# Two-layer graph network: the second layer's accumulating scatter replaced by plain scatters, a read-back and sums by products

### What is the reference?

```python
h = relu(layernorm(x))
x = x + gat(h)                       # layer one: attention over each destination's edges, then ELU
h = relu(layernorm(x))
alpha = concat(h[src], h[dst]) @ weight          # layer two, weight is 256 x 128
alpha = edge_weight * alpha
sums = segment_sum(alpha, src, 12500)
counts = segment_sum(ones, src, 12500)
out = x + sums / max(counts, 1) + bias
```

### What was edited?

The scatter no longer adds. Each edge gets its own row in one of three tables (98, 62 and 36 groups of edges). A table is ordered by blocks of 128 sources, each block padded to pairs of 128 rows. The place of an edge in its table is counted during layer one for the first table, and during layer two for the others: for each block a comparison over the table's edges, a running sum and a predicated copy. A scattered row holds the 128 weighted features, a one, the edge's weight and the source's number within its block. Unused rows are cleared in layer one. While the second table is being written the first is read back, 1024 rows at a time; a mask of sources is compared on VectorE, a product on TensorE sums each pair of 128 rows, and VectorE adds the sum to the block that owns the pair, found by a register load. The third table is read after the last scatter. The four tables of before, their clearing and their reading in the last stage are gone.

```diff
-NACC = 4
-RW = D + 2
+RW = D + 3
+RS = D + 2
+SCAT = (98, 62, 36)
+BACK = (124, 88, 64)
...
+        def rank_bin(dve, r, n, semaphore, turn):
+            lo, hi = SA[r] * GT, (SA[r] + SCAT[r]) * GT
+            dve.tensor_scalar(member[:, 0:hi - lo], bins[:, lo:hi], iota[:, bass.ds(n, 1)], None,
+                              ALU.is_equal).then_inc(semaphore, 1)
+            hold(dve, semaphore, turn * 3 + (COUNTED + 1))
+            dve.tensor_tensor_scan(running[:, 0:hi - lo], member[:, 0:hi - lo], member[:, 0:hi - lo],
+                                   first_at[:, r, bass.ds(n, 1)], ALU.add, ALU.min).then_inc(semaphore, 1)
+            hold(dve, semaphore, turn * 3 + (COUNTED + 2))
+            dve.copy_predicated(place_f[:, lo:hi], member[:, 0:hi - lo], running[:, 0:hi - lo]
+                                ).then_inc(semaphore, 1)
+            hold(dve, semaphore, turn * 3 + (COUNTED + 3))
...
+                with dve.Fori(0, NCH - 2 - COUNT_CHUNKS) as c:
+                    chunk(add=c + COUNT_CHUNKS, norm=c + (COUNT_CHUNKS + 1), look=c + (COUNT_CHUNKS + 2),
+                          between=lambda s: rank_bin(dve, 0, c * CG + s, s_rank, c * CG + s))
...
+                def group_masks(k, first, i):
...
+                    dve.tensor_scalar(pick[:, q, :], drow[q][:], part_base[:, bass.ds(at, 1)], None,
+                                      ALU.is_equal).then_inc(s_pick, 1)
...
+                    dve.tensor_scalar(idx[q][:], slot_f[q][:], trash_f[:], None, ALU.add).then_inc(s_idx, 1)
+
+                def own_masks(k, first, i, b):
...
+                    dve.tensor_tensor(own[j], iota.unsqueeze(1).broadcast_to([P, GT, P]),
+                                      rows[:, :, RW - 1].unsqueeze(2).broadcast_to([P, GT, P]),
+                                      ALU.is_equal).then_inc(s_mask, 1)
+
+                def add_sums(k, r, local, i, b):
...
+                    for h in range(2):
+                        hold(dve, s_redp[j][h], n * 2 + (b // 2 + 1 + 2 * h))
+                        for m in range(HP):
...
+                            to = dve.value_load(owner_row[0:1, bass.ds(pair, 1)], min_val=0, max_val=NB)
+                            here = sums[:, bass.ds(to, 1), :].rearrange("p a c -> p (a c)")
...
+                            dve.tensor_tensor(here, here, ps_red[j][h][:, m * RS:(m + 1) * RS], ALU.add
+                                              ).then_inc(s_reda[j][h] if m else s_adds, 1)
...
+                        def turn(i, last=False):
+                            for q in range(2):
+                                own_masks(k, RA[r - 1], i, 2 * q)
+                                if r == 1:
+                                    for m in range(2):
...
+                                        rank_bin(dve, 2, at, s_rank, NB + k * RANKS + SCAT[0] + at)
+                                if not (last and q):
+                                    group_masks(k, SA[r] + q + 1, i)
+                                own_masks(k, RA[r - 1], i, 2 * q + 1)
+                                add_sums(k, r - 1, 0, i, 2 * q)
+                                add_sums(k, r - 1, 0, i, 2 * q + 1)
...
-                                hold(pool, s_scat[j % NACC], g * 32 + 16 + 16 * (j // NACC))
-                                pool.indirect_dma_start(
-                                    acc[j % NACC], bass.IndirectOffsetOnAxis(ap=idx[q][:, j:j + 1], axis=0),
-                                    val[:, q * GT + j, :], None, compute_op=ALU.add
-                                ).then_inc(s_scat[j % NACC], 16)
+                                for h in range(2):
+                                    hold(pool, s_valc[h], g + 3)
+                                    for j in range(HG):
+                                        tile = h * HG + j
+                                        pool.indirect_dma_start(
+                                            slots[r], bass.IndirectOffsetOnAxis(ap=idx[q][:, tile:tile + 1], axis=0),
+                                            val[:, q * GT + tile, :], None
+                                        ).then_inc(s_scat[q][h], 16)
...
-                    for a in range(NACC):
-                        sp.dma_start(part_acc[q][:, a, :, :], views[a][:, bass.ds(n * CB, CB), :]
-                                     ).then_inc(s_part[q], 16)
```

More of the change, by code:

```diff
@@ L49 @@
 AW = NP + W
-NACC = 4
-RW = D + 2
+RW = D + 3
+RS = D + 2
+SCAT = (98, 62, 36)
+BACK = (124, 88, 64)
+SA = (0, 98, 160)
+RA = (0, 124, 212)
+NSG = sum(SCAT)
+NRG = sum(BACK)
+PAIR = 2 * P
+ZL = NB
+SPARE = (21, 21, 23)
+PADT = E // P
+TRASH = BACK[0] * GT * P
+COUNT_CHUNKS = 5
+COUNT_AT = [2 if s < 6 else 1 for s in range(CT // GT)]
+COUNTED = 3 * sum(COUNT_AT) * COUNT_CHUNKS
 BIG = 1e30
@@ L95, in build @@
     h2_table = dram("h2_table", (AW, D), F32)
-    acc = [dram(f"acc{k}", (AW, RW), F32) for k in range(NACC)]
+    slots = [dram(f"slots{r}", (TRASH + (T - PADT + 2) * P, RW), F32) for r in range(3)]
+    owner_flat = dram("owner_flat", (3, 4 * P), I32)
     whole = ExitStack()
@@ L666, in build @@
         neg_alpha = sb(st, "neg_alpha", [P, CT])
-        windows = sb(st, "windows", [P, AW], I16)
+        pass_at = sb(st, "pass_at", [P, NB + 2])
+        shifted = [sb(st, f"shifted{q}", [P, GT]) for q in range(2)]
+        B = {k: sb(st, "bin_" + k, [P, P]) for k in ("before", "total", "pairs", "end", "at")}
+        bin_i = sb(st, "bin_i", [P, P], I32)
+        past = sb(st, "past", [P, 4, NB])
+        pair_at = sb(st, "pair_at", [P, 4])
+        part4 = sb(st, "part4", [P, 1])
+        owner_f = sb(st, "owner_f", [P, 4])
+        owner = sb(st, "owner", [P, 3, 4], I32)
+        blank_f = sb(st, "blank_f", [1, ZL])
         stage = [sb(st, f"stage{r}", [P, GT], I32) for r in range(RING)]
@@ L734, in _, with blank @@
                                  ).then_inc(s_row, 16)
+                with sp.Fori(0, COUNT_CHUNKS + 2) as c:
+                    chunk_rows(c)
+                sp.wait_ge(s_zero, 16 * (3 * COUNT_CHUNKS + 1))
+                sp.wait_ge(s_blank, 3)
+                for r in range(3):
+                    sp.dma_start(owner_flat[r].rearrange("(p j) -> p j", j=4), owner[:, r, :]).then_inc(s_own, 16)
+                with sp.Fori(0, NCH - COUNT_CHUNKS - 2) as c:
+                    def blank(s):
+                        for r in range(3):
+                            blank_rows(sp, r, c * CG + s, s_zeroed)
+                    chunk_rows(c + (COUNT_CHUNKS + 2), blank)
+                sp.wait_ge(s_own, 48)
             @block.gpsimd
@@ L759, in _ @@
                     first(dve.tensor_copy(tabs[a][2][:], rest))
-                dve.memset(zero_tile[:], 0.0).then_inc(s_zt, 1)
+                dve.memset(zero_pair[:], 0.0).then_inc(s_zt, 1)
+                dve.tensor_scalar(pass_at[:], iota[:, 0:NB + 2], float(W), None, ALU.mult).then_inc(s_wins, 1)
+                for t in range(PADT, T):
+                    dve.memset(place_f[:, t:t + 1], float(P * (t - PADT + 1)))
+                first(dve.tensor_copy(bins[:], hi_src[:]))
+                dve.memset(bins[E % P:P, PADT:PADT + 1], 200.0)
+                first(dve.memset(bins[:, PADT + 1:T], 200.0))
+                first(dve.tensor_scalar(part4[:], con[:, C_PART:C_PART + 1], 4.0, None, ALU.mult))
+                first(dve.tensor_scalar(pair_at[:], iota[:, 0:4], part4[:], None, ALU.add))
                 dve.sem_inc(s_added, 2)
@@ L956, in softmax, with count_bins @@
                     yield
-                def chunk(add=None, norm=None, look=None):
+                def count_bins(n):
+                    for r in range(3):
+                        lo, hi = SA[r] * GT, (SA[r] + SCAT[r]) * GT
+                        dve.tensor_scalar(member[:, 0:hi - lo], bins[:, lo:hi], iota[:, bass.ds(n, 1)], 0.0,
+                                          ALU.is_equal, ALU.add, accum_out=counted[:, r, bass.ds(n, 1)]
+                                          ).then_inc(s_rank, 1)
+                        hold(dve, s_rank, n * 3 + (r + 1))
@@ L977, in chunk @@
                             next(soft)
+                        if between is not None:
+                            between(s)
                     if norm is not None:
@@ L1030, in _, with spreads @@
                 exponentials(0)
-                with act.Fori(0, NCH - 1) as c:
+                def spreads(c, between=None):
                     hold(act, s_alpha, c + 1)
                     for s in range(CG):
[L1034 to L1037, removed]
+                        if between is not None:
+                            between(s)
                         make_spread(c, s)
@@ L1127, in _ @@
                 chunk(norm=0, look=1)
-                with pe.Fori(0, NCH - 2) as c:
+                with pe.Fori(0, COUNT_CHUNKS) as c:
                     chunk(add=c, norm=c + 1, look=c + 2)
+                for r in range(3):
+                    pe.wait_ge(s_cask, r + 1)
```

(164 more changed lines are left out.)

310 lines of the change are left out of this document (182 added, 128 removed).

### What did one profiled run look like?

How to read it: one execution, slowest core, us unless ns; L and a number is a source line. 1 busy time by engine, 2 the same in 40 slices (tenths; PEclk the granted TensorE clock), 3 DMA queues, 4 the chain that set the end, 5 groups by cost and what they waited for, 6 DMA issues and landing times. The chain is left out here.

```text
span 5502.3 us, 99690 instructions
## 1 busy us (share of the span) xinstructions
PE 3191.3 (58%) x23190; PEld 3069.3 (56%) x23190; DVE 2517.8 (46%) x12615; ACT 1715.2 (31%) x4286; POOL 4043.2 (73%) x3169
## 2 busy tenths in 40 slices
PE   2456656555655543246666666666666666666636
PEld 2456655555555543246666666666666666666635
DVE  4798866666666630553333333333333333333336
ACT  1127755555555555421111111111111111111101
POOL 0457777777777777448888888888888888888880
PEclk8778877777777866566666666666666666666658
DMA  4445544444333422334445544544445445544449
GB/s 136 107 124 138 156 123 122 119 118 122 118 119 116 121 72 64 81 71 58 57 57 59 58 57 58 59 58 57 57 58 59 57 57 58 58 57 57 59 73 245
DMA packets 533537, 481.90 MB, mean 88 GB/s; under 512 B 68981, under 2 KB 428401, under 8 KB 533132
## 3 DMA queue, kind: packets, MB, share of 16 engines
q0 software_dynamic: 276544, 207.59, 29.0%
q1 hardware_dynamic: 238298, 237.44, 15.9%
q10 hardware_dynamic: 18338, 32.83, 1.7%
HBM read 325.28 MB, written 154.72 MB: 87 GB/s over the span
## 5 line engine op out<-in xcount | busy, mean ns | idle before, releaser
L1425 POOL DMA_INDIRECT acc<-val,idx x1568 | 2438.6, 1555 | 489.8 <-issue 401.0
L745 POOL DMA_INDIRECT gath<-h_table,stage x1568 | 1515.6, 967 | 513.1 <-issue 476.9
L1365 PE MATMUL ps_sum<-r,equal 128*128 x3136 | 696.8, 354 | 1061.4 <-DVE place L1329 1061.4
L1365 PEld LDWEIGHTS ps_sum<-r,equal 128*128 128x128 f32 x3136 | 680.7, 329 | 1097.8 <-issue 1097.8
L1080 PE MATMUL ps_w<-spread,gath 128*128 128x128 f32 x3136 | 613.7, 376 | 584.5 <-DMA gath<-h_table,stage 358.4
L1080 PEld LDWEIGHTS ps_w<-spread,gath 128*128 128x128 f32 x3136 | 572.9, 282 | 608.5 <-issue 607.3
L1396 ACT ACTIVATE mix<-ps_mix 128x512 f32<-128x512 f32 x392 | 234.1, 597 | 2062.8 <-PE ps_mix L1372 2062.8
L1372 PE MATMUL ps_mix<-equal,place 128*128 128x128 f32 x3136 | 726.6, 425 | 0.0
L1372 PEld LDWEIGHTS ps_mix<-equal,place 128*128 128x128 f32 x3136 | 685.9, 330 | 0.0
L1066 PE MATMUL ps_pick<-tab,onehot 128*128 128x98 bf16 x9408 | 556.1, 225 | 153.6 <-DVE picked L785 116.1
L1019 ACT ACTIVATE spread<-spread,alpha,neg_alpha 128x128 f32<-128x128 f32 x1568 | 624.3, 480 | 24.4
(11 more groups left out here) (232 smaller groups left out, 2175.3 us busy)
## 6 DMA issues: line engine op xcount, KB each, us to landing
lo_rows<-lo_src_flat SPq DMA_DIRECT2D x196, 256.0 KB
lo_rows<-lo_dst_flat SPq DMA_DIRECT2D x196, 256.0 KB
srow<-src_flat SPq DMA_DIRECT2D x196, 256.0 KB, 3.5
acc<-zero_tile ACTq DMA_DIRECT2D x104, 247.5 KB
part_acc<-acc SPq DMA_DIRECT2D x56, 455.0 KB, 6.0
gath<-h_table,stage POOLq DMA_INDIRECT x1568
acc<-val,idx POOLq DMA_INDIRECT x1568, 3.3
h_table<-h_out SPq DMA_DIRECT2D x28, 448.0 KB, 3.1
```

The lines of the kernel that those rows point to most:

```text
L745: pool.indirect_dma_start(gath[:, s, j, :], None, h_table, bass.IndirectOffsetOnAxis(ap=stage[s][:, j:j + 1], axis=0)).then_inc(s_gath[s], 16)
L1365: mm = pe.matmul(ps_sum[q][:, j, :], equal[:, q * GT + j, :], r4[:, bass.ds((i * 2 + q) * GT + j, 1), :].rearrange("p a c -> p (a c)"), st ...
L1425: pool.indirect_dma_start(acc[j % NACC], bass.IndirectOffsetOnAxis(ap=idx[q][:, j:j + 1], axis=0), val[:, q * GT + j, :], None, compute_op ...
```

### How long did it take before?

| | us |
|---|---|
| median of three runs | 5519.18 (5518.75 to 5520.42) |
| span of the profiled execution | 5502.3 |
| GpSimd busy | 4043.2 (73%) |
| TensorE matmul busy | 3191.3 (58%) |
| VectorE busy | 2517.8 (46%) |
| ScalarE busy | 1715.2 (31%) |

### Did it help?

Slower: a run takes 6.3% more time than it did.

The changed kernel took 5866.14 us (5863.41 to 5870.35, four runs), the kernel before in the same session 5518.97 us. The ratio is 1.0631, 95% interval 1.0616 to 1.0646: slower by 347 us. The profiled execution spans 5868.5 us, against 5502.3 us.

What follows compares the result with a forecast made beforehand. The prediction took GpSimd to bound the kernel where the change acts. From 5519 us it took 250 for layer two, added 80 for collisions, took 60 for the last stage and added 20: about 5310 us, range 5070 to 5640.

Steps and rivals of the forecast that it cites:

- first step: Layer two's scatters on GpSimd: a plain scatter costs as much as a gather, 1.29 us, so eight tiles ask 10.3 us, not 14.9.
- The first step that failed: Layer one: VectorE, busy 823 of 1500 us or 5.5 us a group, can take ranks up to the gathers' pace.
- The rank's price: VectorE: a comparison, scan and predicated copy take about 4 us for 784 elements, 2.1 us for 288.
- The 80 us: Layer one: the charge for collisions once ranks raise VectorE to the gathers' pace.
- The second step that failed: Layer two's read-back on VectorE: each addition into a register-chosen row estimated at 0.75 us, a block at 4.2 us.
- a middle group: Layer two's 62 groups of two ranks, masks and two blocks, held by VectorE: about 15 us each, 930 us.
- The forecast for scatter loop and tail: Layer two: 1010, 930, 395 and 340 us for its four parts, 2675 us, 250 less than before.
- The strongest way to slower: Register loads, holds and additions do not overlap: a block costs 6 us, a middle group 19, the run about 5750 us.
- The last stage: End of the kernel, at 248 GB/s: loses 25 MB of reads, 60 us less.
- Clearing and placing: Clearing sums and placing bins cost 20 us.
- the clearing of rows holds layer one back: Experiment's rival, layer one: clearing 83 MB with 294 load-queue issues keeps gathers ending near 2550 us; no chance given.
- additions wait for each other's completion: Experiment's rival, layer two's read-back: additions stay about 1 us apart, run within 100 us of 5866; no chance given.

### Why was the prediction wrong?

The forecast was 5310 us, 209 us faster; the kernel became 347 us slower. Its first step held: a plain scatter was priced as a gather, 1.29 us in place of 1.87, and measured 0.97 us with 0.30 before it wherever nothing held it. In the kernel before, with scatters that write instead of adding and no other change, the run fell to 4571 us. So about 920 us of GpSimd's time were to be had in layer two. The new arrangement used up all of them: its scatter loop and the read-back behind it took 63 us longer than the old loop.

**The main cause is work put on VectorE's one stream of instructions, in two places.** In layer one it counts edges and ranks them; with both left out, and the rows fixed, the run took 5498.6 us, 368 us less. In layer two it adds sums to rows found by a register load; with the rows fixed instead, the run took 5463.7 us, 402 us less. Either loss alone would thus have left the run near the kernel before (5515.6 us in that session); the two together made it slower. With both left out it took 5103.3 us. Even then layer two's scatter loop and read-back took 2586 us, where the old loop with plain scatters took 1996; no run divides these 590 us.

**The first step that failed is the room on VectorE in layer one, which was charged 80 us and lost 349.** The room was taken from busy time: 823 of 1500 us, so 5.5 us a group, plus 4 us for a rank, below the 10.3 us of the gathers. The rank's price was right, though no working was given for it: in the loop it held VectorE from 1812.68 to 1816.70 us, 4.0 us. The room was not there, for two reasons. The stretch took in the end of the loop, where VectorE has almost nothing left to do and where no counting or ranking was put. And busy time leaves out what an in-order engine spends between its instructions. The kernel before, in two stretches parted at 1950 us: length, busy us of matmul, weight load, VectorE, ScalarE and GpSimd, granted clock, DMA share, GB/s.

```profile
700.00:1950.00 1250.00, 739.26 (x8095) 711.22 (x8095) 788.13 (x5134) 723.26 (x2128) 950.41 (x983) 0.77 0.42 120
1950.00:2241.00 291.00, 112.53 (x551) 104.73 (x551) 35.57 (x188) 164.96 (x480) 220.47 (x232) 0.61 0.21 60
```

VectorE's waits for the products of gathered rows in the same two stretches:

```profile
DVE agg L801 <- PE ps_w L1080: 334.6, 88, 9.4
DVE agg L801 <- PE ps_w L1080: 247.1, 29, 10.1
```

Up to 1950 us VectorE waited for those products in 335 of 1250 us. The other 915 us were its own, gaps and short waits included: 7.4 us a group, with 123 groups for the 983 gathers. With a rank of 4.0 us that makes 11.4, above the gathers' 10.3, and the 98 groups with ranks took 11.8 us each on average (1155 us). An ordinary group with a rank took 9.9 us or less (9.9 from one rank's start at 1822.29 us to the next at 1832.19), but the groups that also carry the softmax's steps took 12 us and more. The gathers lost 298 us of the counting and ranking loops to the wait for staged indices, which come when VectorE has added a group. The counting, which got no term of its own, took 12.1 us a group (849 us for 70 groups), and placing the blocks stopped the loop for 52 us. Against 10.3 us a group that is about 130 us for counting, 140 for ranking and 50 for placing, of the 349.

The 80 us were meant for collisions. Collisions there are: GpSimd was busy with the gathers 83 us longer than with counting and ranks left out. But it stood waiting for far longer than that, so they did not set the pace.

The Trainium skill ("DVE: opcode table, instruction layouts, handler registers and perf-mode slots", datapath and trigger behaviour) states that the scan runs at half throughput. The trace agrees: 1.85 us for 784 elements, where the predicated copy took 1.03 us.

**The second step that failed is the price of an addition into a row chosen by a register: 0.75 us were assumed, and it took 1.02 to 1.14.** The prediction knew the load, 0.31 us, and that register operations follow it, but it read no price for them and gave no sum for its 0.75 us. The sequencer, which hands VectorE its instructions in order, is the limit. Its instructions on the line of the register load (minimum/median/maximum ns):

```profile
L1565 DVEq FUSED_REGOPS  x2192: 57/190/211, 3807.5 to 5749.5; - x200
L1565 DVEq TENSOR_LOAD <-hi_dst x1104: 297/303/480, 3807.6 to 5749.2; - x184
L1565 DVEq SEQ_ASSERT  x1104: 23/23/33, 3808.2 to 5749.7; - x184
```

That is two register operations (57 and 190 ns), a load (303 ns) and an assertion (23 ns), 0.57 us for the row alone, before the waits and the addition's address; the addition itself is 0.29 us. With the rows fixed an addition came every 0.45 us, about 0.6 less. There are 1104 of them. A block without scatters took 5.6 us in place of 4.2 (451 us for 80, forecast 340), a middle group 16.6 us in place of 15, a late one 13.3 in place of 11; the first 98 groups, held by GpSimd, took 1022 us where 1010 were forecast. The forecast for scatter loop and tail was 2675 us; they took 2978, and 2578 with the rows fixed.

**The strongest way to slower was named, but for half of the cause.** It foresaw additions and loads that do not overlap and gave 5750 us; its price of 6 us a block was close to the 5.6 measured. Its 19 us for a middle group was too high, and it had no second loss in layer one.

**The last stage** was to lose 60 us of reads, and from the last addition to the end the kernel lost 58. That the sizes meet is in part luck: 25 MB at 248 GB/s are about 100 us, and the prediction does not say why it took 60. Nor did the old last stage begin at 5380 us, as the list of stages has it: its first load was issued at 5334 us. Clearing and placing (20 us) were seen as 14 us between the layers, beside the 52 us of placing within layer one.

**Rivals.** That the clearing of rows holds layer one back is ruled out: with all of it kept and only VectorE's counting and ranking gone, the gathers took 2017 us. That additions wait for each other's completion is ruled out too, since the same waits with fixed rows left them 0.45 us apart. Part of the 402 us saved there may be TensorE's, whose granted clock rose from 0.71 to 0.87 in the middle groups; no run parts the two. What still holds a late group at 12.4 us with fixed rows, while GpSimd needs 10.2, is open.

### What carries over to other kernels?

When a change moves work from the limiting engine to one that looks half idle, take the room from the waits for the limiting engine, not from the complement of busy time; and take it over the groups that will carry the new work, since a loop's last groups can look idle and pull the average down. Price a row chosen by a register by its sequencer instructions: here they cost more than the addition they served. Before building an arrangement around a cheaper instruction, time the old kernel with that instruction alone: it shows how much may be spent on making it usable, here about 940 us.

### What did the runs show of the hardware?

An indirect transfer that adds takes GpSimd 1.55 us for 128 rows of 520 bytes, one that writes 0.96 us, with the same rows and tables. The software queue moved the same 207.59 MB in 276,544 packets with additions and in 100,928 without, so the adding transfers are cut much finer. The queue's row of the kernel before, and of the same kernel with plain scatters:

```profile
q0 software_dynamic: 276544, 207.59, 29.0%
```

```profile
q0 software_dynamic: 100928, 207.59, 15.8%
```

While VectorE ranked, one gather in each group took mostly about 1.7 us instead of 0.95. The timeline of the changed kernel shows it beside the end of the scan and the predicated copy:

```profile
1812.96 0.96 POOL L823 DMA_INDIRECT gath<-h_table,stage  x1 [0.30 <-issue]
1813.34 1.85 DVE L689 TENSOR_TENSOR_SCAN running<-member,first_at 128x784 f32<-128x784 int16 x1 [0.23 <-DVE member L686]
1814.23 1.72 POOL L823 DMA_INDIRECT gath<-h_table,stage  x1 [0.30 <-issue]
1815.34 1.03 DVE L692 COPY_PREDICATED place_f<-member,running 128x784 f32<-128x784 int16 x1
```

With the counting and ranks gone, a gather's mean fell from 1.012 to 0.959 us, 83 us over the 1568.

The scan holds a gather up. All 98 gathers that began while a scan of 784 elements ran, from 0.2 to 1.0 us into it, ended 0.75 to 0.76 us after the scan's end, whatever their start: the earliest took 2.42 us, the latest 1.57. Those that began up to 0.7 us before a scan took about 0.95 us as elsewhere. The predicated copy does the same: 61 scatters of layer two that began 0.05 to 0.26 us into a copy of 0.48 us ended 0.81 to 0.84 us after the copy's end. One of them:

```profile
4819.36 0.48 DVE L692 COPY_PREDICATED place_f<-member,running 128x288 f32<-128x288 int16 x1
4819.41 1.24 POOL L1700 DMA_INDIRECT slots<-val,idx  x1 [0.31 <-issue]
```

The Trainium skill ("SBUF — State Buffer", who interferes with whom) states that VectorE in a mode using two ports, or with two inputs in SBUF against a GpSimd instruction that reads SBUF, contends with GpSimd, and that whichever issues first keeps the shared ports for its whole instruction while the other is blocked. The trace agrees for a gather that begins during a scan, but not the other way round: scans that began while a gather ran took the same 1.85 us. That page names neither the scan nor the predicated copy, and no run here tells which of its two conditions they meet.
